# A four-layer graph network: node maps beside the norm, planes in the second pass of the attention layer, and products ahead of maps

## The diff under test

- Behind layers 1 and 2 the maps of the first 13 tiles may run while the vector engine is in the second half's `tail` and `norm`: its copies of finished tiles (`out(j)`) are put between that half's operations, two at a time. ScalarE's order follows, and asks for the first half's sine before the last sums are out.
- Ahead of each half's maps, and ahead of the last products, TensorE makes ten products of the identity with x (`WARM`), read by nothing.
- In the second pass `Ws_vlin`'s columns and `Wps`'s rows are permuted so that a row is five planes of 32 (four heads of 8). The weights are spread to 32 columns by ScalarE, one multiplication weighs a group, ScalarE makes two of the four `sel` tiles as relu(1 - |place - column|) and copies the weights beside the message. Rows are loaded into four buffers instead of two.

```diff
             v = type("Pass2", (), {})
-            v.h = g(2, GROUP, DIM)
+            v.h = g(DEPTH, GROUP, DIM)
             v.msg = g(2, GROUP, 164)
+            v.spread = g(2, GROUP, V)
+            v.away = g(2, 2, P)
             v.sel = g(2, GROUP, P)
+            assert g.used() <= ACC_AT
             return v
...
                 def load_h(g):
-                    b = g % 2
-                    here = s.p2_in1 if b else s.p2_in0
-                    if g >= 2:
-                        sp.wait_ge(s.p2_messages, g - 1)
+                    b = g % DEPTH
+                    here = p2_in[b]
+                    if g >= DEPTH:
+                        sp.wait_ge(s.p2_messages, g - DEPTH + 1)
                     if g < GROUPS:
...
             def prep(l):
+                ready, ready_turned = features(l), features_turned(l)
                 for j0, j1 in HALVES:
                     roots(l, j0, j1)
-                unrolled(SLOTS, [(-1, features(l)), (0, features_turned(l))])
+                    unrolled(j1 - j0, [(-1, lambda i: ready(j0 + i)), (0, lambda i: ready_turned(j0 + i))])
             def relu_out(g):
...
             def after_second():
-                post_windows(1)
-                for j0, j1 in HALVES:
-                    function(Nv.small[:, 4:6, j0:j1], Nv.small[:, 2:4, j0:j1], ACT.Sin, 2 * math.pi)
-                    roots(2, j0, j1)
-                unrolled(SLOTS, [(-1, features(2)), (0, features_turned(2))])
-            prep(0)
+                turned, out = sums_turned(1), sums_out(1)
+                ready, ready_turned = features(2), features_turned(2)
+                for i in range(SLOTS + 2):
+                    if i < SLOTS:
+                        turned(i)
+                    if i >= 2:
+                        out(i - 2)
+                    if i == HALF + 5:
+                        function(Nv.small[:, 4:6, 0:HALF], Nv.small[:, 2:4, 0:HALF], ACT.Sin, 2 * math.pi)
+                roots(2, 0, HALF)
+                ready(0)
+                for j in range(HALF):
+                    if j + 1 < HALF:
+                        ready(j + 1)
+                    ready_turned(j)
+                    if j == 2:
+                        function(Nv.small[:, 4:6, HALF:SLOTS], Nv.small[:, 2:4, HALF:SLOTS], ACT.Sin, 2 * math.pi)
+                roots(2, HALF, SLOTS)
+                ready(HALF)
+                for j in range(HALF, SLOTS):
+                    if j + 1 < SLOTS:
+                        ready(j + 1)
+                    ready_turned(j)
+            for j0, j1 in HALVES:
+                roots(0, j0, j1)
+            unrolled(SLOTS, [(-1, features(0)), (0, features_turned(0))])
             barrier(act, "act")
...
                 barrier(act, "act")
+                def spread(g):
+                    b = g % 2
+                    weights = aux[:, g * GROUP:(g + 1) * GROUP, 0:4]
+                    if g == GROUPS:
+                        act.wait_ge(s.p2_more, 1)
+                    if g >= 2:
+                        act.wait_ge(s.p2_messages, g - 1)
+                    act.activation(P2.spread[:, b].rearrange("p t (h c) -> p t h c", h=4),
+                                   weights.unsqueeze(3).broadcast_to([P, GROUP, 4, 8]), ACT.Copy).then_inc(s.p2_spread, 1)
+                def places(g):
+                    b = g % 2
+                    if g >= 2:
+                        act.wait_ge(s.p2_mm, 2 * g - 2)
+                    act.activation(P2.msg[:, b, :, 160:164], aux[:, g * GROUP:(g + 1) * GROUP, 0:4], ACT.Copy)
+                    for t in (2, 3):
+                        e = g * GROUP + t
+                        act.activation(P2.away[:, b, t - 2, :], column[:], ACT.Abs, bias=in_window[:, e:e + 1], scale=-1.0).then_inc(act_own, own.step())
+                    act.wait_ge(act_own, own.n)
+                    act.activation(P2.sel[:, b, 2:4], P2.away[:, b], ACT.Relu, bias=unity[:], scale=-1.0).then_inc(s.p2_places, 1)
+                unrolled(ALL_GROUPS, [(-1, spread), (0, places)])
+                act.wait_ge(act_own, own.n)
+                act.sem_inc(act_own, own.reset())
                 barrier(act, "act")
...
                 return stage
+            warmed = itertools.count(1)
+            def products_on_x(count):
+                for _ in range(count):
+                    nc.tensor.matmul(bank[:, OUT_BANKS[3], 0:480], ident[:], x[:, 0:3, :].rearrange("p j c -> p (j c)"),
+                                     start=True, stop=True)
+            def warm():
+                pe.wait_ge(s.norm_ends, next(warmed))
+                products_on_x(WARM)
             def prep(l):
-                unrolled(SLOTS, [(0, features_turns(l)), (2, features_products(l))])
+                turns, products = features_turns(l), features_products(l)
+                pe.wait_ge(s.acc_out, l * SLOTS)
+                warm()
+                unrolled(HALF, [(0, turns), (2, products)])
+                pe.wait_ge(s.h_out, l * SLOTS + HALF)
+                warm()
+                unrolled(SLOTS - HALF, [(0, lambda i: turns(HALF + i)), (2, lambda i: products(HALF + i))])
             def hidden(g):
...
                     ready_products(i)
-                for j in range(HALF - 1, SLOTS):
+                ready(HALF - 1)
+                ready_products(HALF - 1)
+                pe.wait_ge(s.h_out, SLOTS + HALF)
+                warm()
+                for j in range(HALF, SLOTS):
                     ready(j)
                     ready_products(j)
-            prep(0)
+            warm()
+            unrolled(SLOTS, [(0, features_turns(0)), (2, features_products(0))])
             barrier(pe, "pe")
...
                     pe.wait_ge(s.p2_messages, g + 1)
+                    pe.wait_ge(s.p2_places, g + 1)
                     for i in range(2):
...
                 barrier(pe, "pe")
+                products_on_x(WARM)
                 post_windows(3)
...
             big = Nv.big.rearrange("p (j c) -> p j c", c=DIM)
-            def mean_var(src, width, mean, rstd, eps, scratch, j0, j1):
+            def mean_var(src, width, mean, rstd, eps, scratch, j0, j1, ends=False, among=None):
                 m, r = stats[:, mean, j0:j1], stats[:, rstd, j0:j1]
                 V_.tensor_reduce(m, src, AX, ALU.add).then_inc(dve_own, c.step())
+                if among:
+                    among()
                 dve.wait_ge(dve_own, c.n)
...
                 dve.wait_ge(dve_own, c.n)
+                if ends:
+                    dve.sem_inc(s.norm_ends, 1)
                 tt(scratch, src, bc(m, 2, width), ALU.subtract).then_inc(dve_own, c.step())
+                if among:
+                    among()
                 dve.wait_ge(dve_own, c.n)
                 tt(scratch, scratch, scratch, ALU.mult).then_inc(dve_own, c.step())
+                if among:
+                    among()
                 dve.wait_ge(dve_own, c.n)
                 V_.tensor_reduce(r, scratch, AX, ALU.add).then_inc(dve_own, c.step())
+                if among:
+                    among()
                 dve.wait_ge(dve_own, c.n)
                 inverse_root(r, width, eps, stats[:, 8, j0:j1], stats[:, 9, j0:j1])
-            def norm(l, j0, j1):
+            def norm(l, j0, j1, among=None):
                 xs, hs = x[:, j0:j1, :], big[:, j0:j1, :]
                 scale0, shift0 = stats[:, 0, j0:j1], stats[:, 1, j0:j1]
-                mean_var(xs, DIM, 1, 0, 1e-5, hs, j0, j1)
+                mean_var(xs, DIM, 1, 0, 1e-5, hs, j0, j1, ends=l == 2 or j1 == SLOTS and l < 3, among=among)
                 tt(shift0, shift0, scale0, ALU.mult).then_inc(dve_own, c.step())
...
                     tt(xs, xs, hs, ALU.add).then_inc(dve_own, c.step())
+                    if among:
+                        among()
                     dve.wait_ge(dve_own, c.n)
...
                     hv = hs[:, :, S:DIM]
+                    dve.sem_inc(s.norm_ends, 1)
                     tt(nv, hv, hv, ALU.mult).then_inc(dve_own, c.step())
...
                     dve.wait_ge(dve_own, c.n)
+                    if among:
+                        among()
                     tt(res, res, conv[:, :, 0:DIM], ALU.add).then_inc(dve_own, c.step())
+                    if among:
+                        among()
                     dve.wait_ge(dve_own, c.n)
...
                     dve.wait_ge(dve_own, c.n)
-                    for lo, wide in ((0, 16), (64, 8), (96, 8), (128, 8)):
-                        part = acc[:, :, lo:lo + 4 * wide].rearrange("p j (h c) -> p j h c", h=4)
-                        tt(part, part, bc(Nv.rden, 3, wide), ALU.mult).then_inc(dve_own, c.step())
+                    for lo in range(0, 160, V):
+                        part = acc[:, :, lo:lo + V].rearrange("p j (h c) -> p j h c", h=4)
+                        tt(part, part, bc(Nv.rden, 3, 8), ALU.mult).then_inc(dve_own, c.step())
                     dve.wait_ge(dve_own, c.n)
...
                 sums_whole(l)
```

(53 more changed lines are left out.)

## The computation

```python
h = relu(layernorm(x)); x = x + L0(h, ...)     # tensor product, segment_sum by src
h = relu(layernorm(x)); x = x + L1(h, ...)     # sums by dst; cos(angle)*sc + sin(angle)*conv
h = relu(layernorm(x)); x = x + L2(h, ...)     # means by dst; sc + alpha*conv
h = relu(layernorm(x)); x = x + L3(h, ...)     # attention by dst
# L3, behind the edge products:
ex = jnp.exp(a - amax[dst]);  den = segment_sum(ex, dst);  alpha = ex / (den[dst] + 1e-16)
hs = (m2_s @ Ws_vlin).reshape(e, H, AS_)                                  # H=4 heads, AS_=16
hv = jnp.einsum('ecx,cd->edx', m2_v, Wv_vlin).reshape(e, H, AV, 3)        # AV=8
agg = segment_sum(alpha * jnp.concatenate([hs, hv.reshape(e, H, AV * 3)], -1), dst)
out = node + concat([agg_s @ Wps, einsum('ncx,cd->ndx', agg_v, Wpv)])
```

## The kernel as it stood

| | |
|---|---|
| time, median of 3 | 7921.35 us (7919.03 to 7937.32) |
| profiled execution: its time, its span | 7916.97 us, 7915.2 us |
| busy: TensorE, vector engine, ScalarE, GpSimd | 87%, 85%, 43%, 63% of the span |
| mean granted TensorE clock | 0.917 of full speed |

### Its profile

One profiled execution on the slowest core, in us unless ns is written; L12 is line 12 of the kernel. 1 busy time (PEld: TensorE's weight loads), 2 busy tenths in 40 slices (PEclk: granted clock), 3 DMA queues, 4 the chain that ended last, 5 costly groups with the idle time before them and its releaser, 6 DMA issues. The chain is left out here.

```text
span 7915.2 us, 109816 instructions
## 1 busy us (share of the span) xinstructions
PE 6899.0 (87%) x32226; PEld 4699.7 (59%) x32226; DVE 6714.8 (85%) x19247; ACT 3381.0 (43%) x8563; POOL 4984.9 (63%) x4078
## 2 busy tenths in 40 slices
PE   2999999998599999979999968999999999894667
PEld 1444444444455555545555547888888888783555
DVE  5899999998478888768888858999998888887885
ACT  1444444444233333333333335666666666662001
POOL 0677777776077777547777708777788888881000
PEclk9999999999599999979999968999999998996887
DMA  4899999999322222112222203333322222221442
GB/s 171 146 167 167 166 166 167 166 168 167 101 64 65 65 66 65 47 46 68 69 68 68 69 28 77 86 87 87 84 84 83 83 82 80 82 83 40 131 132 80
DMA packets 459683, 776.83 MB, mean 98 GB/s; under 512 B 96721, under 2 KB 310966, under 8 KB 458838
## 3 DMA queue, kind: packets, MB, share of 16 engines
q0 software_dynamic: 274944, 469.50, 31.9%
q1 hardware_dynamic: 178246, 299.52, 12.2%
q10 hardware_dynamic: 5904, 0.79, 0.1%
HBM read 464.60 MB, written 304.85 MB: 97 GB/s over the span
## 5 line engine op out<-in xcount | busy, mean ns | idle before, releaser
L1382 DVE TENSOR_TENSOR work<-work 128x128 f32<-128x128 f32 (+3 forms) x5519 | 2308.0, 455 | 59.8 <-DMA work<-src_sum 25.7
L598 POOL DMA_INDIRECT fore<-node_table,src_i x1664 | 1710.2, 1028 | 664.3 <-issue 502.2
L638 POOL DMA_INDIRECT src_sum<-work,put_i x832 | 1322.3, 1589 | 629.9 <-ACT work L842 460.1
L598 POOL DMA_INDIRECT fore<-src_table,src_i x784 | 1030.0, 1314 | 416.1 <-issue 238.6
L1169 PE MATMUL bank<-work 128*128 128x384 f32 (+1 forms) x3328 | 1200.8, 504 | 10.5 <-DVE work L1382 10.5
L598 POOL DMA_INDIRECT fore<-dst_table,dst_i x784 | 900.9, 1149 | 238.9 <-issue 238.9
L1169 PEld LDWEIGHTS bank<-work 128*128 128x128 f32 x3328 | 604.0, 191 | 689.1 <-issue 316.0
L1382 DVE TENSOR_TENSOR work<-work,bank 128x384 f32 (+6 forms) x2080 | 897.4, 432 | 77.5 <-issue 66.5
L1269 PE MATMUL bank<-ident,work 128*128 128x128 f32 x4704 | 697.6, 287 | 209.6 <-DVE work L1382 209.6
L854 ACT ACTIVATE work<-bank 64x512 f32<-64x512 f32 x416 | 246.1, 592 | 1438.4 <-PE bank L1136 1438.4
L1121 PE MATMUL bank<-work 128*128 128x480 f32 x1664 | 786.0, 607 | 3.6 <-DVE work L1382 3.2
(11 more groups left out here) (239 smaller groups left out, 12632.4 us busy)
## 6 DMA issues: line engine op xcount, KB each, us to landing
edge_h<-work SPq DMA_DIRECT2D x196, 320.0 KB, 2.4
work<-edge_h SPq DMA_DIRECT2D x196, 320.0 KB, 2.9
work<-keys SPq DMA_DIRECT2D x196, 256.0 KB, 5.8
fore<-node_table,src_i POOLq DMA_INDIRECT x1664
work<-in_edge_attr SPq DMA_DIRECT2D x196, 128.0 KB, 5.8
src_sum<-work SPq DMA_DIRECT2D x4, 6240.0 KB, 40.7
work<-src_sum SPq DMA_DIRECT2D x100, 240.0 KB, 4.0
src_sum<-work,put_i POOLq DMA_INDIRECT x832, 5.8
```

What stands on the lines that cost most here:

```text
L598: return pool.indirect_dma_start(dst, None, table, bass.IndirectOffsetOnAxis(ap=idx, axis=0), bounds_check=bound, oob_is_err=True)
L638: pool.indirect_dma_start(src_sum[t], bass.IndirectOffsetOnAxis(ap=put_i[:, e:e + 1], axis=0), E.run[:, g % 2, t * 480:(t + 1) * 480], Non ...
L1382: return V_.tensor_tensor(o, p, q, op)
```

## A guess before measuring

The prediction took the vector engine to set the second pass's pace, with ScalarE and TensorE just below. Its terms, minus 161, 33, 25 and 15, sum to minus 234: 7690 us, range 7630 to 7780.

## Measured

The edit saved 2.6% of the run time.

The changed kernel takes 7710.41 us (median of 8, 7693.40 to 7741.92) against 7920.75 us for the kernel before (7909.90 to 7937.32): ratio 0.9738, 95% interval 0.9718 to 0.9758. The forecast was 7690, 7630 to 7780.

What follows compares the result with a forecast made beforehand.

Steps and rivals of the forecast that it cites:

- The largest term: Second pass: vector engine sets the pace, 208 groups at 1.7 us, 354 us instead of about 515, minus 161 us.
- the second largest: Last products behind the second pass: 300 instructions take 31 to 40 us instead of 73, minus 33 us.
- the four stretches that the forecast priced: Second pass minus 161 us, last products behind it minus 33, behind first middle layer minus 25, behind second minus 15.
- The allowance up to 1.7: Second pass: the vector engine's new work comes to about 1.6 us a group, and 1.7 us was taken.
- should end the wait for rows: Second pass: four buffers end the vector engine's wait for a group's loaded rows, 0.33 us a group.
- with the clock held by products ahead of them: Behind the second pass: products ahead keep TensorE off the low clock, so the stage's 73 us become 31 to 40.
- behind layer 1 minus 15 where 25 were forecast: Behind the first middle layer: thirteen tiles leave the path, 27 us, and the sine wait shrinks about 10; taken as minus 25.
- behind layer 2 minus 17 where 15 were: Behind the second middle layer: the same overlap of thirteen tiles, taken as minus 15 us.
- about repay themselves: Behind the middle layers: the second ten products cost some 10 us on the path, regained in twelve faster maps.
- elsewhere nothing: All stretches outside the four priced ones, the start included: no change in time.

## Afterwards

### Why the prediction was right in its sum, and wrong in some of its terms

The forecast was 7690 us, 234 less than before; the kernel takes 7710, against 7921 before. The largest term was right in mechanism and size, the second largest failed. In the profiled execution, the four stretches that the forecast priced gave 194 us; that the sum came nearer is in part luck, since the other 31 us came from stretches priced at nothing, 24 of them from a start that another execution did not repeat.

**The main cause: the second pass, forecast at minus 161 us, measured at minus 161.** Its loop over 208 groups went from 521.4 to 360.8 us (515 and 354 were forecast: both 6 or 7 us low, which cancels), and the kernel before with the new second pass alone took 7766 us, 159 less than the 7925 beside it. The forecast took a group's pace from the vector engine's work. From start to start, four products of 256, 128, 128 and 128 elements held it 0.33, 0.41 (two) and 0.20 us; the one product of 640 holds it 0.73, where 0.80 were forecast by scale. Half the comparison takes 0.33 us instead of 0.60, the two sums 0.24 each, and a copy of 0.08 has gone to ScalarE: 1.54 us a group, where 1.6 were forecast. With four buffers and the old work a group took 2.09 us in the median. The allowance up to 1.7 was right too: the mean is 1.73, since 31 of 207 spacings are longer.

The three fewer products save 0.94 - 0.73 = 0.21 us for the same 640 elements, 0.07 us each. The Trainium skill ("VectorE: DVE Perf Modes", section "The TRN2 errata — SBUF-src ops pay a fixed extra latency per instruction") says that operations that read SBUF pay a fixed extra cost per instruction, so that fewer and longer ones are better; the trace agrees, with these 0.07 us.

**Two halves of that gain.** The forecast named four row buffers only as what "should end the wait for rows", and the trace before put 32 us of the vector engine's waiting down to them. With four buffers alone in the kernel before the loop fell by 60 us, to 461.7; with the new work but two buffers it fell by 87, to 434.5. Each was needed for the whole 161: put on top of the new work, the buffers were worth 74 us. The quicker the group, the less time a load has to land before its buffer is wanted: with the new work and two buffers the waits for rows came to 49 us, against 32 with the old. Of the 28 us by which the buffers' 60 exceed the waits for rows, 16 are waits for nothing that the profile shows (17.8 to 1.9 us) and some 10 are shorter busy time (449.0 to 438.8 us). Why these fell was not tried; in that loop the granted clock was 0.94 instead of 0.87.

**Wrong: the products ahead of the last stage, forecast at minus 33 us, measured at minus 2.** The step that failed is "with the clock held by products ahead of them". TensorE ran at the full clock through the ten products and some 5 us more; then the same pair of instructions went from 0.43 to 0.69 us and a tile from 1.7 to 3.0 us, with no gap in TensorE's work to explain it. Without the products it began at the low clock, rose to the full one for two tiles (0.43 us) and fell again, and the stage took 0.8 us less. The forecast took the stage behind layer 1, which ran 40 us at the full clock (191 instructions in 20 us), as a sign that a stage keeps a clock that it starts with. The transposes and maps there, of 96 rows, kept it; these, of 64 and 32 rows, did not, in either of two profiled executions with the ten products ahead. What in them matters was not tried.

**Half right: behind layer 1 minus 15 where 25 were forecast, behind layer 2 minus 17 where 15 were.** The overlap of the first 13 tiles' maps with the second half's norm did what was forecast: their copies stand between that half's operations, and the waits for the two halves' sines fell by 8.6 us, where 10 were forecast. Without any products it gave 24 us behind layer 1. The forecast saw that the second ten products come behind the thirteenth copy and stand on the path. That they "about repay themselves" held behind layer 2, where the maps then took 1.16 us a tile. It failed behind layer 1, where the clock fell again after two tiles and a tile took 2.09 us as before: without any products this stretch took 130.3 instead of 139.6 us, that behind layer 2 162.5 instead of 160.5. Without products the whole kernel took 7733 us, not told apart from the changed kernel's 7710 by their intervals.

**Missed: "elsewhere nothing".** The profiled execution was also 24 us quicker at the start, where layer 0's maps ran at the full clock behind the products. The forecast gave no reason for its nothing there. The clock column of the kernel before reads 1.00, but no record of the clock exists so early in that trace; the durations (1.01 us for a pair that takes 0.59 at the full clock) showed the low clock. The gain cannot be counted on: the same program up to that point, in another execution, was back at the low clock from the third tile on and took 224.8 us.

The Trainium skill ("TensorE: Matmul & The Clock Gate", section "What's actually happening") says of the point at which the clock rises that it is "run-variable". These two starts differ little in that, with 10.60 and 10.09 us for the ten products; what made 200.2 and 224.8 us of the same instructions was how long the full clock lasted behind them.

### What to carry to other kernels

Price a loop at the engine that sets its pace by start-to-start spacings, not by listed durations (0.33 for 0.41 us): that gave 1.6 for a measured 1.54 us. When a loop is made quicker, its loads can need more buffers, and a wait that looks small beside the slow loop (32 of 521 us) can hide more: the buffers that end it were worth 60 us there and 74 in the quick loop. Idle products that lift the clock are worth only what the stage behind them keeps: look in a timeline for where the same instruction changes its duration, and put them where the engine would be idle anyway, not behind a signal that comes last.

### What the runs showed of the hardware that was not expected

- A TensorE without visible gaps can fall to the low clock: the last stage shows 20.00 of 20 us busy at a granted clock of 0.50 (1.2 GHz), the stage behind layer 1 20.00 of 20 at 1.00 (2.4 GHz), and one window of the last stage 20.00 of 20 at a mean of 0.65, in which the clock fell. Busy time does not say which of the two levels holds.
- The same instructions ran differently: from the maps of layer 0's first tile to those of its last, behind the same ten products, 28.6 us passed in one execution and 50.6 us in another.
- The trace of the kernel before holds no clock record ahead of 226 us, and its clock column reads 1.00 there while the durations show the low clock.
